# Dense transfers on ScalarE's queue, blocks alone on SyncE's, and dense rounds four ahead of block rounds

### Which function is being tuned?

```python
h = tok(x, W, b)                                # 16x16 patches -> 64 columns
h = concatenate([cls_tok, h], axis=1)           # 197 tokens an image
h = h + attn(layernorm(h), Wq, Wk)              # softmax(q k' / 8) x, over 197 tokens
xn = layernorm(h) * gamma + beta
logits = xn @ Wr + br                           # 8 experts
top_vals, top_idx = top_k(logits, 2)
w_full = sum over the two of softmax(top_vals) * one_hot(top_idx)
y = sum over e of (gelu(xn @ W1[e] + b1[e]) @ W2[e] + b2[e]) * w_full[..., e]
return h + y
```

### Which lines change?

The weight tiles `wb` are now loaded for a whole dense quad at a time, by two DMAs that ScalarE issues in round 0 and in the fifth round of each quad; ScalarE also issues all stores of dense results but the last. SyncE is left with the blocks, whose offsets it reads for six blocks at a time, waiting for each block's slot just before its load, with the saving of the weights of the second dense batch ahead of block 24. The first dense batch is routed in two steps of the attention stage instead of four, its weights by token are formed by GpSimd at step 32 and turned by VectorE before step 33; the second batch is turned in round 6. The block part of every round is moved four rounds behind the dense part (`SKEW`), so there are 72 instead of 68 passes of the loops.

```diff
     PAIR_COLS = pair_weights.shape[2]
     SLOTS = 24
+    READ = 6
+    SKEW = 4
     SAVE_START = 6
     ROUND = 2.0 ** 23
...
         ROUTE_START = BATCH + 1
-        DENSE_START = SPARSE + BATCH + 1
+        DENSE_START = SPARSE + BATCH + 2
         def sorting(t):
...
                 return DENSE_BATCHES - 1, None
             b, phase = divmod(t - DENSE_START, BATCH)
-            return (b, phase) if b >= 0 else (None, -1)
+            return (b, phase) if b >= 0 and phase < 2 else (None, -1)
         EMBED = (range(0, 2), range(2, 3), range(3, 4), range(4, KC))
...
         z1_done = sem("z1_done")
         gelu_ready = sem("gelu_ready")
-        SHARES = E // 2
-        wb_loaded = [sem(f"wb_loaded{c}") for c in range(2 * SHARES)]
+        wb_loaded = [sem("wb_loaded0"), sem("wb_loaded1")]
         y_done = sem("y_done")
         weighted_ready = sem("weighted_ready")
...
                                          w_turned[r:r + ROUTES, :, 0:last_n - first_n]).then_inc(w_saved, 16)
-                def spread_weights(c):
-                    u, e = c // SHARES, 2 * (c % SHARES)
-                    sp.wait_ge(w_saved, 16 * SAVES * (u // BATCH + 1))
-                    wait(sp, weighted_ready, 2 * (c - 2 * SHARES) + 2)
-                    for half in range(2):
-                        rows = w_rows[E * half + e:E * half + e + 2, u, :, :].rearrange("e k n -> e (k n)")
-                        sp.dma_start(wb[u % 2][D * half:D * half + D, e:e + 2, :],
-                                     rows.unsqueeze(0).to_broadcast([D, 2, T])).then_inc(wb_loaded[c % (2 * SHARES)], 16)
-                def load_group(k):
-                    for b in group(k):
-                        wait(sp, block_stored[b % SLOTS], 16 * (b // SLOTS))
-                    if len(group(k)) == 0:
-                        return
-                    first, count = first_block(k), len(group(k))
-                    pieces = block_places[0:1, 2 * first:2 * (first + count)].rearrange("o (b k) -> o b k", k=2)
+                def load_blocks(first, end):
+                    pieces = block_places[0:1, 2 * first:2 * end].rearrange("o (b k) -> o b k", k=2)
                     rows = places(pieces[:, :, 0], (PAIRS * CAP_BLOCKS + PAIRS - 1) * P * ROW)
                     weights = places(pieces[:, :, 1], PAIRS * P * PAIR_COLS)
-                    for b, row, weight in zip(group(k), rows, weights):
+                    for b, row, weight in zip(range(first, end), rows, weights):
                         s = b % SLOTS
+                        wait(sp, block_stored[s], 16 * (b // SLOTS))
                         sp.dma_start(block_rows[s][:, :], rows_at(row)).then_inc(block_loaded[s], 16)
                         sp.dma_start(block_pair[s][:, :],
                             .then_inc(block_loaded[s], 16)
-                sp.wait_ge(tok_done, NQ)
                 save_weights(0)
-                for c in range(2):
-                    spread_weights(c)
-                save_weights(1)
                 sp.wait_ge(table_loaded, 16)
                 sp.wait_ge(pairs_saved, 16 * 5 * E)
                 sp.wait_ge(pads_saved, 16 * (PAIRS + 1))
                 sp.wait_ge(rows_scattered, 16 * SPARSE * PIECES)
-                AHEAD = 3
-                for k in range(AHEAD):
-                    load_group(k)
-                for c in range(2, SHARES + 1):
-                    spread_weights(c)
-                for r in range(TURNS):
-                    u, e = divmod(r, E)
-                    load_group(r + AHEAD)
-                    if e % 2 == 0 and r // 2 + SHARES + 1 < SHARES * DENSE:
-                        spread_weights(r // 2 + SHARES + 1)
-                    if e == 6 and u > 0:
-                        sp.wait_ge(sum_ready, E * u)
-                        sp.dma_start(out_dense[u - 1, :, :], result[(u - 1) % 2][:, :]).then_inc(out_stored[(u - 1) % 2], 16)
+                for first in range(0, NB, READ):
+                    if first == SLOTS:
+                        for batch in range(1, DENSE_BATCHES):
+                            save_weights(batch)
+                    load_blocks(first, min(first + READ, NB))
                 sp.wait_ge(sum_ready, E * DENSE)
                 sp.dma_start(out_dense[DENSE - 1, :, :], result[(DENSE - 1) % 2][:, :])\
...
                 pe.wait_ge(h1_ready, NQ)
                 pe.wait_ge(xc2_ready, NQ)
-                for r in range(TURNS + 4):
-                    if 0 <= r - 3 < TURNS:
-                        pair_second_layers(r - 3)
+                for r in range(TURNS + SKEW + 4):
+                    k = r - SKEW
+                    if 0 <= k - 3 < TURNS:
+                        pair_second_layers(k - 3)
                     if 0 <= r - 2 < TURNS:
                         second_layer(r - 2)
-                    if r < TURNS:
-                        turn_blocks(r)
-                    if 0 <= r - 4 < TURNS:
-                        turn_back(r - 4)
-                    if 0 <= r - 1 < TURNS:
-                        pair_first_layers(r - 1)
+                    if 0 <= k < TURNS:
+                        turn_blocks(k)
+                    if 0 <= k - 4 < TURNS:
+                        turn_back(k - 4)
+                    if 0 <= k - 1 < TURNS:
+                        pair_first_layers(k - 1)
                     if r < TURNS:
                         first_layer(r)
...
                         act.wait_ge(router_vec, VEC * batch + 13)
                         exponent()
-                    if dense_phase == 3:
+                    if dense_phase == 1:
                         act.wait_ge(dense_vec, DENSE_VEC * dense_batch + 12)
                         exponent()
...
                     last.then_inc(pair_y_ready, 1)
+                def spread_weights(u):
+                    act.wait_ge(w_saved, 16 * SAVES * (u // BATCH + 1))
+                    wait(act, weighted_ready, E * (u - 1))
+                    for half in range(2):
+                        rows = w_rows[E * half:E * half + E, u, :, :].rearrange("e k n -> e (k n)")
+                        act.dma_start(wb[u % 2][D * half:D * half + D, :, :],
+                                      rows.unsqueeze(0).to_broadcast([D, E, T])).then_inc(wb_loaded[u % 2], 16)
+                def store_dense(u):
+                    act.wait_ge(sum_ready, E * u + E)
+                    act.dma_start(out_dense[u, :, :], result[u % 2][:, :]).then_inc(out_stored[u % 2], 16)
                 steps(step)
                 act.preload_act_table_set("gelu_and_others")
-                for r in range(TURNS + 4):
-                    if 0 <= r - 3 < TURNS:
-                        take_pair_y(r - 3)
-                    if r < TURNS:
-                        take_turned(r)
-                    if 0 <= r - 1 < TURNS:
-                        pair_gelus(r - 1)
+                act.wait_ge(tok_done, NQ)
+                for r in range(TURNS + SKEW + 4):
+                    k = r - SKEW
+                    u, e = divmod(r, E)
+                    if 0 <= k - 3 < TURNS:
+                        take_pair_y(k - 3)
+                    if 0 <= k < TURNS:
+                        take_turned(k)
+                    if 0 <= k - 1 < TURNS:
+                        pair_gelus(k - 1)
                     if r < TURNS:
                         gelus(r)
+                    if r == 0:
+                        spread_weights(0)
+                    if e == 4 and u + 1 < DENSE:
+                        spread_weights(u + 1)
+                    if e == 6 and 0 < u < DENSE:
+                        store_dense(u - 1)
             @block.vector
...
                             count_blocks(*TABLE[slot])
                         if dense_batch is not None and dense_phase is not None:
-                            at = 4 * dense_phase + slot
-                            if dense_phase < 3:
-                                choice(dense_batch, at, at + 1)
+                            if dense_phase == 0:
+                                choice(dense_batch, 3 * slot, 3 * slot + 3)
                             elif slot:
-                                choice(dense_batch, at - 1, at)
+                                choice(dense_batch, 11 + slot, 12 + slot)
                     def maxima(q):
...
                 def weigh_expert(g):
                     u, e = divmod(g, E)
-                    if e % 2 == 0:
-                        dve.wait_ge(wb_loaded[g // 2 % (2 * SHARES)], 32 * (u // 2) + 32)
+                    if e == 0:
+                        dve.wait_ge(wb_loaded[u % 2], 32 * (u // 2) + 32)
                     dve.wait_ge(y_done, g + 1)
                     wait(dve, sum_ready, g - 1)
...
                             norm_block(begun, n, b)
-                steps(step, {-1: set_up_attention})
-                for batch in range(DENSE_BATCHES):
-                    turn_weights(batch)
-                blocks_of_round(-1, 0)
-                for r in range(TURNS + 4):
```

(15 more changed lines are left out.)

### What did one profiled run look like?

One profiled execution on the slowest core, in us unless ns is written; L12 is line 12 of the kernel. 1 busy time (PEld: TensorE's weight loads), 2 busy tenths in 40 slices (PEclk: granted clock), 3 DMA queues, 4 the chain that ended last, 5 costly groups with the idle time before them and its releaser, 6 DMA issues.

```text
span 874.7 us, 18632 instructions
## 1 busy us (share of the span) xinstructions
PE 721.4 (82%) x5538; PEld 437.0 (50%) x5538; DVE 628.9 (72%) x1983; ACT 538.7 (62%) x1654; POOL 422.0 (48%) x474
## 2 busy tenths in 40 slices
PE   5999999999999999999987506888877777877882
PEld 2456565656565656565544303554544444544551
DVE  1566787877787878778888524777777777877873
ACT  1476766665757666658676404767676666667671
POOL 0200000665757665757576700455455554555564
PEclk9899999999999999999999656999999999989996
DMA  9549764856465636354512126556655555665530
GB/s 354 221 188 191 221 228 135 254 151 221 156 235 179 237 128 231 131 201 161 210 40 48 35 63 160 151 149 166 151 149 151 151 144 149 160 153 155 132 99 26
DMA packets 98536, 141.48 MB, mean 162 GB/s; under 512 B 52340, under 2 KB 88309, under 8 KB 94453
## 3 DMA queue, kind: packets, MB, share of 16 engines
q1 hardware_dynamic: 86661, 129.30, 49.0%
q0 software_dynamic: 11776, 11.00, 4.3%
HBM read 123.60 MB, written 18.55 MB: 163 GB/s over the span
## 4 chain that ended last, share of the span: by engine, by line
PE 35%; SPq 31%; DVE 17%; issue 8%; ACT 6%; DMA 2%; POOL 0%; POOLq 0%; DVEq 0%; ACTq 0%
PE psum L488 10%; SPq L372 9%; SPq L420 8%; SPq L419 8%; PE psum L527 5%; SPq L405 5%; PE psum L513 5%; PE psum L622 3%; PE psum L501 2%; DVE nmax L1177 2%; ACT probs L778 2%; PE psum L556 2%; PE psum L558 2%; PE psum L637 2%; DVE xc L1281 1%
## 5 line engine op out<-in xcount | busy, mean ns | idle before, releaser
L1436 POOL DMA_INDIRECT out_sorted<-sorted_result,block_rows x176 | 173.3, 984 | 185.3 <-DVE sorted_result L1316 154.5
L1411 POOL DMA_INDIRECT sorted_rows<-rows_all,row_at x192 | 197.3, 1028 | 61.2 <-issue 59.3
L488 PE MATMUL psum<-xt,tok_w_sb 128*64 128x392 f32 x768 | 156.3, 518 | 6.7 <-DMA xt<-x_in 6.7
L879 ACT ACTIVATE pair_gelu<-psum,block_pair 128x128 f32<-128x128 f32 x352 | 97.7, 374 | 48.2 <-PE psum L697 44.3
L1423 POOL TENSOR_TENSOR h_store<-hidden_hi,hidden_lo 128x394 f32<-128x394 f32 x32 | 32.8, 1026 | 180.5 <-DVE hidden_lo L1275 135.8
L769 ACT ACTIVATE probs<-psum,nmax 99x197 f32<-99x197 f32 x256 | 107.2, 430 | 9.3 <-DVE nmax L1177 9.2
L685 PE MATMUL psum<-mats_sb,normed 128*128 128x128 f32 x176 | 34.0, 300 | 94.4 <-DVE normed L1333 94.3
L1177 DVE TENSOR_REDUCE nmax<-psum 99x2 f32<-99x394 f32 x128 | 69.0, 559 | 29.0 <-PE psum L501 28.4
L1323 DVE BATCH_NORM_STATS2 stats<-block_rows 128x6 f32<-128x64 f32 x176 | 39.0, 221 | 67.4 <-DMA block_pair<-pair_weights 66.2
L685 PEld LDWEIGHTS psum<-mats_sb,normed 128*128 128x128 f32 x176 | 19.1, 147 | 136.6 <-issue 136.6
L513 PEld LDWEIGHTS psum<-mats_sb,probs 99*99 99x99 f32 x512 | 52.9, 169 | 57.8 <-ACT probs L778 37.2
(11 more groups left out here) (184 smaller groups left out, 1625.9 us busy)
## 6 DMA issues: line engine op xcount, KB each, us to landing
xt<-x_in SPq DMA_DIRECT2D x31, 2352.0 KB, 9.2
block_pair<-pair_weights SPq DMA_DIRECT2D x176, 129.5 KB, 2.2
wb<-w_rows SPq DMA_DIRECT2D x64, 197.0 KB, 3.6
block_rows<-sorted_rows SPq DMA_DIRECT2D x176, 34.0 KB, 2.0
sorted_rows<-rows_all,row_at POOLq DMA_INDIRECT x192
out_sorted<-sorted_result,block_rows POOLq DMA_INDIRECT x176, 2.7
xt<-x_in SPq DMA_DIRECT2D x3, 784.0 KB, 6.3
out_dense<-result SPq DMA_DIRECT2D x8, 197.0 KB, 3.6
```

Of the source, the lines that this page charges most:

```text
L488: last = nc.tensor.matmul(tok_bank[D * half:D * half + D, 0:2 * PATCHES], tok_w_sb[:, c, :], xt[p][:, c, half, :], start=(c == 0), stop=(c ...
L879: last = nc.scalar.activation(pair_gelu[k % 2][:, n, h, :], bank[:, n, :], ACT.Gelu, bias=bias[:, 2 * P + h:2 * P + h + 1])
L1411: nc.gpsimd.indirect_dma_start(sorted_rows, bass.IndirectOffsetOnAxis(row_at[:, u // BATCH, r:r + 1], 0), rows_all[:, u, m, :], None).then ...
L1436: nc.gpsimd.indirect_dma_start(out_sorted, bass.IndirectOffsetOnAxis(block_rows[s][:, ID:ID + 1].bitcast(u32), 0), sorted_result[s][:, :], ...
```

### What were the times without the change?

| what | value |
|---|---|
| time, median of 3 | 877.74 us (877.42 to 882.45) |
| profiled execution, its own time | 876.48 us |
| its span in the trace | 874.7 us |
| TensorE busy, matmuls | 721.4 us (82%) |
| VectorE busy | 628.9 us (72%) |
| ScalarE busy | 538.7 us (62%) |
| GpSimd busy | 422.0 us (48%) |
| chain that ended last, by engine | PE 35%, SPq 31%, DVE 17%, issue 8%, ACT 6%, DMA 2% |

### What was expected?

SyncE's queue was taken to bound the kernel. Start 519 + 59 x 4.45 + 8 x 3.5 = 810 us, plus 15 to the span's end (825) and 3 from span to time: 828 us, range 806 to 852.

### Did it help?

The edit saved 4.7% of the run time.

The changed kernel takes 837.29 us (833.95 to 837.93, 4 runs), the kernel before 879.51 us (877.42 to 882.45, 4 runs): a ratio of 0.9526, 95% interval 0.9497 to 0.9555. It is 42 us faster.

The account below looks back on a forecast made before the run.

Parts of the forecast that it names:

- What bound the kernel: Second-stage rounds: SyncE's queue, not a computing engine, sets 5.0 us a round; the change leaves SyncE about 4.1 us.
- Six blocks to a read should save little: SyncE's register reads: reading offsets for six blocks at once saves little, as read time seems to grow with its values.
- The round, put at 4.45 us: Second-stage rounds after the change: SyncE needs about 4.1 us, TensorE and VectorE 3.9; with their coupling, 4.45 us.
- The 59 rounds that were meant: Rounds after the first block is turned and before the eight with blocks alone, entered as 59 x 4.45 us.
- the allowance for coupling: Per round: engines holding each other up lift SyncE's about 4.1 us to 4.45 us.
- The eight rounds of blocks alone: End of the second stage: eight rounds, not four, have blocks alone, put at 3.5 us each.
- The bursts, named as the way to no gain: Dense quads: 1.6 MB transfers hold up block loads, 6 us in each of eight quads, round VectorE-bound at 4.6: 885 us.
- The start, put at 519 us for the first block: Stage boundary: dense weights ready before attention ends; VectorE awaits the first tile; first block turned at 519, not 524.9 us.
- the end after the last block turned back: End of the kernel: 15 us from the last block turned back to the end of the span.
- from span to time: Difference between the profiled span and the kernel's time, added as 3 us.

### Why was the prediction right, and where its terms were off?

The prediction said 828 us, 806 to 852, faster; measured were 837.3 us.

**What bound the kernel.** The prediction read from the chain of waits that SyncE's queue set the rounds of the second stage, at 5.0 us a round, and that the change would bring SyncE down to about 4.1 us a round. That held: six blocks now take SyncE 8.68 us, which is 3.98 us a round. The main cause of the gain is that SyncE has time to run ahead and block loads are late less often: over 540 to 870 us VectorE waited 46.9 us for block loads in 46 waits before, and 20.6 us in ten waits after. Three runs show that it is SyncE's load that does this. With only the dense transfers moved to ScalarE the kernel before went from 878.2 to 859.0 us (VectorE's waits for blocks 34.9 us). With three extra loads per six blocks put on SyncE, which wait for nothing of the dense part, the changed kernel went from 837.3 to 862.3 us (waits 42.9 us); how much of this is issue time and how much the 100 KB that they move was not parted. The third adds no traffic: with one of the two register reads, 1.27 us per six blocks, taken off SyncE and every transfer kept (each block then uses another pair's weights), the changed kernel went from 837.3 to 819.6 us (waits 8.6 us). The busy time of the engines stayed as it was (TensorE 721.4 and 720.0 us).

In the Trainium skill, DMA: Bandwidth & Descriptors, section Issuing engines are not separate DMA queues, it says that issuing from several engines only saves the sequencer's time to initiate a DMA, "which is usually small relative to the DMA itself". The trace agrees for one transfer: an issue takes 0.5 us from start to start and a block load 2.2 us to land. But here the issues stand one behind another: two issues and the reading of two offsets fill 1.45 us of SyncE's time for each block, and their sum, not the landing of one load, set the pace.

**Where the gain lies.** Dense transfers off SyncE: 19 us. The new block loading (places read before the wait for a slot, six blocks to a read): 10 us, as putting the old loading back gave 847.4 us. The remaining 12 us or so, 859.0 to 847.4 us between the kernel with only the dense transfers moved and that one, are mostly the order at the stage boundary. Take the time outside rounds 8 to 63, counted from the last attention result: it was 96.5 us with only the dense transfers moved, 85.5 us in the changed kernel without the distance of four rounds between dense and block work, and 85.0 us with it. So the new order is worth some 11 us and the distance nothing that shows; without it the kernel took 833.7 us. From the last attention result to the first block load there were 24.5 us with only the dense transfers moved and 14.0 us in the changed kernel, as the first dense weights are turned earlier and saving the second batch no longer stands in front of the blocks. No run changed this order alone.

**Six blocks to a read should save little.** Right as to the read itself, 1.26 us for six values and 0.66 for three, but the prediction overlooked that the read now comes before the wait for the slot. With the old order a load followed a late store after 1.58 us, in the changed kernel after 0.14 us. The run that put the old loading back changed the order and the number of blocks together, so that the order is the cause of the 10 us is likely and not shown.

**The round, put at 4.45 us.** The 59 rounds that were meant took 4.56 us on average (527.2 to 796.2 us), so the term was 6.5 us too short in all. The reason given, that TensorE, VectorE and ScalarE hold each other up at about 4.45 us, was not how it comes about: rounds are 4.03 us when nothing is late, and one round in most quads is 7 to 13 us. That the two came out near each other is in part luck: the allowance for coupling had no row behind it, and it covered late loads for which the sum had no term. The eight rounds of blocks alone took 2.96 us each instead of 3.5 (819.9 - 796.2 = 23.7 us), which gave 4.3 us back.

**The bursts, named as the way to no gain.** The prediction's way to no gain was that whole weight tiles of 1.6 MB hold up the block loads, at 6 us in each of eight dense quads. The bursts were real, but smaller than these 48 us. With the weight tiles loaded in shares of a quarter the kernel took 818.2 us, 19 us less; by the traces 14 us of that are in rounds 8 to 63, and the rest is mostly the start, where VectorE then waits for a share and not for a whole tile. The Trainium skill, same page, section Measured (HBM→SBUF, 128 partitions, SWDGE, issued from GpSimd), says "Batch DMAs to ≥1 MiB for ≥75% of peak", which is about the rate of the transfer itself. For a transfer that is not on the path the runs showed the opposite: quarter-size transfers, four times as many, were 19 us better.

**The start, put at 519 us for the first block.** This was the term most off: 525.8 us, 7 us late. The prediction had the first weights turned before the attention stage ends. The instruction stands before VectorE's last step, but behind its wait for the logits of the step before (504.12 us), so it ran at 504.26 us; after that came the saving of the weights and 11 us for a 1.6 MB tile, and VectorE stood idle for 10.15 us until it had landed. About 4 of the 7 us are not of the change: the attention stage ended at 493.0 us in the trace of before, but at 496.7 to 499.8 us in all the others, also where its code was the old one. Why, no run shows.

**The sum of the terms.** 6.8 us for the start, 1.4 for the passage to the first full round, 6.5 for the rounds, less 4.3 for the last rounds: 10.4 us, which is the 837.9 us of the profiled execution against the 827.6 us to which the terms add up. Two small errors cancel: the end after the last block turned back took 16.2 instead of 15 us, and from span to time it is 1.8 us in both kernels and not the 3 us that were added.

### What carries over to other kernels?

When a queue that issues transfers has as much to do as the round is long, what counts is not its mean but whether it can run ahead again after one late transfer. Take other transfers off it, read registers before waiting for the buffer, and keep large transfers that share the DMA engines in small pieces spread over time. A part of a change that looks like its idea (here the distance of four rounds) should be undone alone before it is believed: what it gained after the first block was turned, 5.7 us, it lost before.

### What did the runs show of the hardware that was not expected?

A register read from the table costs by value, about 0.21 us each on SyncE (1.26 us for six, 0.66 for three), whatever number of blocks is read at once. A load of 130 KB issued by SyncE 2 us after two transfers of 788 KB issued by ScalarE took 10.4 us to land, where the median of such loads was 2.2 us in the kernel before; in those 12 us ScalarE's queue had 62% of the DMA engines' time and SyncE's 23%. The unhindered pattern of four rounds, 16.1 us, was the same in every kernel with the dense transfers off SyncE. In it VectorE was busy 15.1 us and TensorE 14.7 us at a granted clock of 1.00, so these two are the likely limit; no run tested it.
